# Layer 0 maxima ahead of the last layer 1 parts, and the first chunk's row factors spread by TensorE, in a two-layer graph attention kernel

## The edit

In the AB phases the layer 0 maxima move ahead of the last feature group's split and of one high part. What is left of the last split (its second half) and two of the high parts are put into the first step as events `LS` and `HI`, and `order_first` is the sequence of that step, with the tiles of layer 0 placed earlier in it. In phases A and AB the row factors of the first chunk come to `Rb` by four transposes on TensorE and a copy on ScalarE, and no longer through DRAM; the later chunks still come from DRAM. `split_features` and `high` move out of `features` and take `ph` as an argument; their bodies are unchanged.

```diff
--- before.py
+++ after.py
@@ -52,6 +52,22 @@
 
 
 
+
+    def order_first(do_l):
+        events = []
+        for h in range(H):
+            a = [("A", i) for i in (range(8), range(8, 12), range(12, 16), ())[h]]
+            g = [("G", h, i) for i in range(G)]
+            load = [("L", 2, h)] if do_l else []
+            if h == 0:
+                events += a[0:4] + [("LS", NC - 1)] + [g[0], a[4], ("HI", NC - 2), a[5], g[1], ("HI", NC - 1), a[6]]
+                events += load + [g[2], a[7], g[3], ("EB", h)]
+            elif h < H - 1:
+                events += [a[0], a[1], g[0], g[1], a[2]] + load + [g[2], a[3], g[3], ("EB", h)]
+            else:
+                events += [("EA",), g[0], g[1]] + load + [g[2], g[3], ("X1", 0), ("EB", h)]
+        return events
+
     def order(do_a, do_b, do_l):
         events = []
...
@@ -76,7 +92,7 @@
 
 
     def vector_order(kind, events):
-        work = [e for e in events if e[0] in ("A", "G", "X1")]
+        work = [e for e in events if e[0] in ("A", "G", "X1", "LS", "HI")]
         own = compared(kind)[0]
         out_order = []
@@ -86,7 +102,7 @@
                     out_order += [("N", nxt[1], nxt[2]), e, ("S", nxt[1], nxt[2])]
                 else:
                     out_order += [e]
-            elif e[0] == "X1":
+            elif e[0] in ("X1", "LS", "HI"):
                 out_order += [e]
             elif ("N", e[1], e[2]) not in out_order:
...
@@ -98,7 +114,7 @@
 
     step_a = order(1, 0, 1)
     STEP_A_FIRST, STEP_A, STEP_A_END = step_a, step_a[:4] + [("X1", 1)] + step_a[4:], [("X1", 0)]
-    STEP_AB, STEP_AB_NO_LOAD, STEP_B = order(1, 1, 1), order(1, 1, 0), order(0, 1, 0)
+    STEP_AB_FIRST, STEP_AB, STEP_AB_NO_LOAD, STEP_B = order_first(1), order(1, 1, 1), order(1, 1, 0), order(0, 1, 0)
     NR = CRING
 
     ctx = ExitStack()
...
@@ -270,7 +286,7 @@
             for ph in range(1, B):
                 features("AB", ph)
                 for c in range(NC):
-                    steps("AB", STEP_AB if ph < B - 1 or c < NC - 2 else STEP_AB_NO_LOAD, ph, c)
+                    steps("AB", STEP_AB_FIRST if c == 0 else STEP_AB if ph < B - 1 or c < NC - 2 else STEP_AB_NO_LOAD, ph, c)
             features("B", B)
             for c in range(NC):
@@ -357,7 +373,6 @@
                         load_rb(ph - 1, 0, h)
                 if kind != "B":
                     store_rows(kind, ph, 0)
-                    load_rb(ph, 0, H)
                 if kind == "A":
                     turn_mask(1)
                 for c in range(NC):
@@ -625,6 +640,8 @@
                     if both and t >= 2:
                         low(t - 2)
                 exps(0)
+                act.wait_ge(S["rb_spread"], ph + 1)
+                nc.scalar.activation(Rb[:, H, :], accB[:, 0, :], ACT.Copy).then_inc(S["rb_made"], 1)
                 scale_features(0)
                 move_rows(kind, ph, 0)
                 for t in range(1, NC):
@@ -767,6 +784,16 @@
                         last = nc.tensor.matmul(misc_ps[:, 0:COLS[L]], ysums[:, kc:kc + 1].to_broadcast([P, P]),
                                                 WT[L][:, kc, :], start=kc == 0, stop=kc == KC - 1)
                     last.then_inc(S["misc_done"], 1)
+
+                def spread_rows():
+
+                    pe.wait_ge(S["exp_ready"], 2 * layer_index(ph, 0) + 2)
+                    if kind == "AB":
+                        pe.wait_ge(S["b_moved"], H * NC * (ph - 1) + 1)
+                    for k in range(CH):
+                        last = nc.tensor.transpose(accB[:, 0, k * P:(k + 1) * P],
+                                                   R[:, H, k:k + 1].to_broadcast([P, P]), ident[:, :])
+                    last.then_inc(S["rb_spread"], 1)
 
                 def turn_rows(L):
...
@@ -803,6 +830,7 @@
                     feats(0, t)
                 turn_max(0)
                 mean(0)
+                spread_rows()
                 turn_rows(0)
 
             def steps(kind, events, ph, c):
...
+            def split_features(ph, t, halves=(0, 1)):
...
-                def split_features(t, halves=(0, 1)):
...
@@ -991,24 +1019,22 @@
                     move_features(3)
                     maxima(1)
                     shifted(1)
-                    split_features(0)
+                    split_features(ph, 0)
                     mean(1)
                     for t in range(1, NC - 1):
-                        split_features(t)
-                        high(t - 1)
-                    split_features(NC - 1, [0])
-                    high(NC - 2)
+                        split_features(ph, t)
+                        high(ph, t - 1)
                     if not both:
-                        split_features(NC - 1, [1])
-                        high(NC - 1)
+                        split_features(ph, NC - 1)
+                        high(ph, NC - 2)
+                        high(ph, NC - 1)
+
                 if kind != "B":
                     maxima(0)
                     shifted(0)
+                    if both:
+                        split_features(ph, NC - 1, [0])
                     mean(0)
-                    if both:
-
-                        split_features(NC - 1, [1])
-                        high(NC - 1)
                     wait_alone(dve, S["misc_used"], misc_before_layer(kind, ph, 0) + 3)
 
             def steps(kind, events, ph, c):
@@ -1016,10 +1042,19 @@
                 vec, act_ = compared(kind)
                 before = compares_before(kind, n)
                 for e in vector_order(kind, events):
+                    if e[0] == "LS":
+                        split_features(ph, e[1], [1])
+                        continue
+                    if e[0] == "HI":
+                        high(ph, e[1])
+                        continue
                     if e[0] == "A":
                         j = e[1]
+                        if j == 0 and c == 0:
+                            dve.wait_ge(S["rb_made"], ph + 1)
+                        elif j == 0:
+                            dve.wait_ge(rb_in[H], 16 * ((NC - 1) * ph + c))
                         if j == 0:
-                            dve.wait_ge(rb_in[H], 16 * n + 16)
                             for r in range(ROWS):
                                 dve.wait_ge(mask_in[r], 16 * n + 16)
                         if j % 2 == 0:
```

More of the change, by code:

```diff
@@ L207, in gat_two_layers @@
             a_moved a_den a_rec a_sum x1_ready mean_added b_moved b_sum b_den x2_ready
-            out_done rows_out rb_in0 rb_in1 rb_in2 rb_in3 rb_in4 passed""".split()
+            out_done rows_out rb_in0 rb_in1 rb_in2 rb_in3 rb_in4 rb_spread rb_made passed""".split()
         S = {n: sem(n) for n in names}
@@ L885, in mean_variance, with high @@
                 last.then_inc(S[f"mv_ready{L}"], 1)
+            def split_features(ph, t, halves=(0, 1)):
+                js = slice(CH * t, CH * t + CH)
+                i = NC * (ph - 1) + t
+                raw = S1[:, js, :].rearrange("p j (h e) -> p (j h) e", h=H)[:, :, 0:CF]
+                parts = Sw[:, js, :, :, :].rearrange("p j h a e -> p (j h) a e")
+                if 0 in halves:
+                    if t == 0:
+                        dve.wait_ge(S["ones_ready"], ph)
+                        dve.wait_ge(S["exp_ready"], 4 * ph)
+                        dve.wait_ge(S["x2_ready"], H * NC * (ph - 1) + 1)
+                    else:
+                        dve.wait_ge(S["sw_ready"], i)
+                    ws = wv[:, js, :].rearrange("p j h -> p (j h)").unsqueeze(2)
+                    nc.vector.tensor_tensor(split, raw, ws.to_broadcast([P, CH * H, CF]), ALU.mult)\
+                        .then_inc(S["s_made"], 1)
+                    dve.wait_ge(S["s_made"], i + 1)
+                    nc.vector.tensor_copy(parts[:, :, 0, :], split).then_inc(S["s_chain"], 1)
+                    dve.wait_ge(S["s_chain"], 3 * i + 1)
+                    nc.vector.tensor_tensor(split, split, parts[:, :, 0, :], ALU.subtract)\
+                        .then_inc(S["s_chain"], 1)
+                if 1 in halves:
+                    dve.wait_ge(S["s_chain"], 3 * i + 2)
+                    nc.vector.tensor_copy(parts[:, :, 1, :], split).then_inc(S["s_chain"], 1)
+                    dve.wait_ge(S["s_chain"], 3 * i + 3)
+                    nc.vector.tensor_tensor(parts[:, :, 2, :], split, parts[:, :, 1, :], ALU.subtract)\
+                        .then_inc(S["sw_ready"], 1)
+            def high(ph, t):
+                dve.wait_ge(S["n_made"], NC * (ph - 1) + (t + 1))
+                nc.vector.tensor_copy(Sv[:, CH * t:CH * t + CH, :, 0, :].rearrange("p j h e -> p (j h) e"),
+                                      S1[:, CH * t:CH * t + CH, :]
+                                      .rearrange("p j (h e) -> p (j h) e", h=H)[:, :, 0:CF])\
+                    .then_inc(S["n_high"], 1)
             def features(kind, ph):
```

## What the kernel has to compute

```python
# layer 0: one head of 256
h = relu(layernorm(x)) @ W0.T
e = leaky_relu((h @ a_src)[:, :, None] + (h @ a_dst)[:, None, :], 0.2)
alpha = softmax(where(adj == 0, -1e9, e), axis=-1)
x = x + einsum('bij,bjo->bio', alpha, h)
# layer 1: four heads of 64
f = (relu(layernorm(x)) @ W1.T + b).reshape(B, N, H, c)
logits = leaky_relu(s_src[:, :, None, :] + s_dst[:, None, :, :], 0.2)   # per head
probs = softmax(where(adj == 1, logits, -9e15), axis=2)
x = x + einsum('bijh,bjhc->bihc', probs, f).reshape(B, N, H * c)
```

## Baseline

| what | before |
|---|---|
| time, median of three runs | 2893.46 us |
| the profiled execution's own time | 2893.4 us |
| its span | 2891.3 us |
| TensorE matmul busy | 2507.4 us (87%) |
| VectorE busy | 2008.3 us (69%) |
| ScalarE busy | 1631.4 us (56%) |
| GpSimd busy | 1367.9 us (47%) |
| TensorE idle before the turned maximum (L757), until VectorE's `d_part` (L904) | 71.5 us in 9 waits, the longest 10.0 |
| TensorE idle before layer 0 tiles (L821), until VectorE's tile (L1027) | 71.4 us in 32 waits, the longest 8.9 |
| TensorE idle before layer 1 groups (L840), until VectorE's bits (L1096) | 65.2 us in 29 waits, and 46.3 in 7 of phase B |
| TensorE, 589.0 to 599.0 us | 0.09 us busy, granted clock 0.73 |
| TensorE, 599.0 to 609.5 us | 2.98 us busy, granted clock 0.50 |
| TensorE, 609.5 to 612.5 us | 2.96 us busy, granted clock 0.50 |
| TensorE, 612.5 to 615.5 us | 3.00 us busy, granted clock 0.73 |
| TensorE, 615.5 to 636.0 us | 20.50 us busy, granted clock 1.00 |
| TensorE, 636.0 to 677.0 us | 40.71 us busy, granted clock 1.00 |
| comparison on ScalarE (L649), 128x512 | 721 ns, x1728 |
| comparison on VectorE (L1072), 128x512 | 629 ns, x320 |
| layer 0 tile on VectorE (L1027), 128x512 | 838 ns, x512 |

### Profiler output for the unedited kernel

How to read it: one execution, slowest core, us unless ns; L and a number is a source line. 1 busy time by engine, 2 the same in 40 slices (tenths; PEclk the granted TensorE clock), 3 DMA queues, 4 the chain that set the end, 5 groups by cost and what they waited for, 6 DMA issues and landing times. The chain is left out here.

```text
span 2891.3 us, 56693 instructions
## 1 busy us (share of the span) xinstructions
PE 2507.4 (87%) x22166; PEld 2256.3 (78%) x22166; DVE 2008.3 (69%) x3326; ACT 1631.4 (56%) x3058; POOL 1367.9 (47%) x1757
## 2 busy tenths in 40 slices
PE   4986999979998899979999699997999979996686
PEld 3875888768887788858888588885888868885686
DVE  1557776686667676776776777768777587766996
ACT  4026665565555655656556555566556565653564
POOL 2113554545544345553555444453555535544566
PEclk9998999989999899989999899998999989998898
DMA  7641333223342134322433213341343223200010
GB/s 130 75 52 29 60 68 57 40 37 63 64 54 50 30 64 66 45 48 36 65 63 45 54 31 68 64 64 29 61 68 56 41 38 56 49 16 23 16 42 19
DMA packets 197737, 147.26 MB, mean 51 GB/s; under 512 B 143072, under 2 KB 144224, under 8 KB 197472
## 3 DMA queue, kind: packets, MB, share of 16 engines
q1 hardware_dynamic: 179040, 110.07, 16.0%
q0 software_dynamic: 18432, 33.56, 14.0%
HBM read 193.60 MB, written 50.66 MB: 84 GB/s over the span
## 5 line engine op out<-in xcount | busy, mean ns | idle before, releaser
L649 ACT ACTIVATE shared<-Rb,w 128x512 int8<-128x512 f32 x1728 | 1083.7, 721 | 362.0 <-DVE shared L1092 358.5
L821 PE MATMUL accA<-S,shared 128*128 128x257 f32 x4096 | 975.9, 391 | 75.0 <-DVE shared L1027 71.4
L840 PE MATMUL accB<-Sw,shared 128*128 128x195 bf16 x7680 | 977.3, 250 | 70.9 <-DVE shared L1096 65.2
L821 PEld LDWEIGHTS accA<-S,shared 128*128 128x128 f32 x4096 | 772.8, 194 | 184.8 <-DVE shared L1027 83.4
L846 PE MATMUL accB<-Sv,shared 128*128 128x130 f16 x7680 | 764.1, 223 | 0.0
L840 PEld LDWEIGHTS accB<-Sw,shared 128*128 128x128 fp8e4 x7680 | 640.7, 98 | 121.7 <-issue 83.1
L1027 DVE SCALAR_TENSOR_TENSOR shared<-Rb,w,mask 128x512 f32<-128x512 f32 x512 | 421.8, 838 | 387.3 <-PE accA L821 341.5
L846 PEld LDWEIGHTS accB<-Sv,shared 128*128 128x128 fp8e4 x7680 | 577.8, 99 | 0.9
L468 POOL TENSOR_SCALAR shared<-shared 128x260 f32<-128x260 f32 x128 | 130.3, 1018 | 721.9 <-ACT shared L691 721.8
L1092 DVE TENSOR_TENSOR shared<-shared,mask 128x512 uint32<-128x512 uint32 x432 | 329.0, 762 | 191.6 <-ACT shared L649 149.0
L1096 DVE TENSOR_TENSOR shared<-shared,mask 128x512 uint32<-128x512 uint32 x512 | 396.7, 775 | 8.9
(11 more groups left out here) (103 smaller groups left out, 2393.9 us busy)
## 6 DMA issues: line engine op xcount, KB each, us to landing
Rb<-R_dram SPq DMA_DIRECT2D x160, 256.0 KB, 3.5
adj_bytes<-in_adj POOLq DMA_DIRECT2D x128, 256.0 KB, 5.3
xb<-in_x SPq DMA_DIRECT2D x32, 512.0 KB, 3.9
out<-xb SPq DMA_DIRECT2D x32, 512.0 KB, 2.8
mask<-adj_bytes SPq DMA_TRANSPOSE x128, 4.4
shared<-in_W SPq DMA_DIRECT2D x2, 256.0 KB, 2.9
R_dram<-R_rows SPq DMA_DIRECT2D x8, 32.0 KB, 1.8
a_cols<-in_a SPq DMA_DIRECT2D x8, 0.2 KB, 11.4
```

The costliest lines, as they stand in the source:

```text
L649: last = nc.scalar.activation(cmp[:, slot, jj // 2, of_pair(jj % 2, 0, CI)], Rb[:, h, :], ACT.Sign, bias=w[1][:, JG * g + jj, h:h + 1], sc ...
L821: last = nc.tensor.matmul(accA[:, k, 0:F + 1], tiles[:, j % RING, k * P:(k + 1) * P], S0[:, j, 0:F + 1], start=j == 0, stop=j == NJ - 1)
L840: nc.tensor.matmul(acc[:, bank, col:col + NS], bits[:, g % BRING, 1, jj // 2, of_pair(jj % 2, k * P, P)], Sw[:, j, h, :, :].rearrange("p a ...
```

## Measured

New time over old: 1.0066, so slower.

The changed kernel took 2913.32 us (median of four runs, 2912.85 to 2915.78) against 2894.75 us of the kernel before (2893.43 to 2896.14): 18.6 us more, a ratio of 1.0066 with a 95% interval of 1.0048 to 1.0083. The span of its profiled execution is 2910.7 us, against 2891.3.

A forecast was written before the change was run, and what follows sets the result against it. The prediction took TensorE to be starved where the change acts. About 2 to 3 us lost per phase, less the first phase's gain, gave 7 x 2.2 - 4 = +11 us, 2904 us; range 2880 to 2920 us.

The forecast's parts named there:

- The main cause: First step of each AB phase: late high parts delay rest, low part, scaling and first comparison, so TensorE idles 6.9 us.
- The first tile of the step: Start of the first step: TensorE gets its first tile near 603.3 us, 6.2 us earlier in each of seven phases.
- The first comparison on ScalarE: First step: comparisons begin near 623.6 us, where before they began at 611.82.
- the chain: First step: second high part ends near 616.3 us, then rest 2.2, low part 1.1, scaling 1.9 and 1.9, comparison 2.5.
- The hole: First step: TensorE runs dry near 620.9 us and idles 6.9 us, until 627.7.
- The half clock behind the hole: TensorE after its idle time in the first step: half clock may cost up to 2 us.
- The delay at the step's end: Before layer 1's last four groups: the copy of the layer 0 sums delays the next chunk by about 1.4 us.
- The sum of these at the second step's first tile: Each of seven phases: about 2 to 3 us lost in all, taken as 2.2 us.
- The first phase: Start of the run: the missing DRAM trip gives about 4 us, once.
- The strongest way to the other side: First step: low parts arrive some 3 us earlier than chained, the hole shrinks to 3 us, time near 2880 us.

The follow-up runs named there:

- the run with the old order of tiles: The changed kernel with four layer 0 tiles in each head again, the last four ahead of the last head's groups; 2936.82 us.
- The three experiments on the changed kernel: The changed kernel with split and high parts ahead of the tiles (2874.26 us), scaling ahead of the low parts (2884.00), or the old tile order (2936.82).

## Afterwards

### Why the prediction was right in its direction and short in its size

The prediction was 2904 us, a loss of about 11 us, within 2880 to 2920; the kernel took 2913.32, a loss of 18.6 us against a run of the kernel before that took 2894.75.

The main cause is the one that it named. In each of the seven AB phases the last two high parts of layer 1 moved from ahead of the first step into it, behind tiles and groups on VectorE. GpSimd's rests wait for them, ScalarE's low parts for those, and ScalarE's first comparison stands behind the low parts in ScalarE's queue. In the second AB phase it started at 622.23 us where it had started at 611.82, though the step itself had begun 8.7 us earlier (600.82 for 609.54). TensorE ran out of work and idled 8.59 us there, and 7.3 to 8.6 us in the seven phases. With the half split and the high parts moved ahead of the step's tiles and all else left as changed, the kernel took 2874.26 us instead of 2913.32: 39 us, more than the whole loss. With only the 3.4 us of scaling of layer 0 features taken out from between the low parts and the comparison, the hole shrank to 5.22 us and the time to 2884.00 us.

Point by point:

- The first tile of the step was to reach TensorE 6.2 us earlier. It was 7.9, because VectorE's half split took 4.9 us (593.51 to 598.36) instead of the 6.7 that was carried over from the old trace: its cast took 0.70 us instead of 2.55, as GpSimd's rest, during which it had started in the old order, was over by then (593.27).
- The first comparison on ScalarE was forecast near 623.6 us, behind the high parts, the rest, the low part and the scaling, and came at 622.23, in a trace that is 0.8 us ahead: within 0.6 us of the chain. That it came so near is luck, as two errors cancelled: VectorE began 1.7 us sooner, and four of its own comparisons took 3.60 us instead of 1.67 beside GpSimd's rest.
- The hole was forecast at 6.9 us and was 8.59. TensorE had started sooner and lost less to the clock, so it also ran dry sooner, at 617.76 (618.6 with the 0.8 us) for the 620.9 forecast; it resumed at 626.35 (627.2) for 627.7. An earlier start of TensorE's work is worth nothing while the item that ends the hole keeps its time.
- The half clock behind the hole was given "up to 2 us" and not put into the sum. It cost 2.6 us: the tile took 3.59 us for 1.8 and the group behind it 3.06 for 2.3. This is the term of the sum that was mis-sized most. The page "TensorE: Matmul & The Clock Gate" of the Trainium skill, section "What's actually happening", has it that "the default state is throttled, and activity releases the throttle"; the trace agrees, with a granted clock of 0.50 for 5.3 us behind the idle stretch.
- The delay at the step's end was to be 1.4 us, and was put down to the copy of the layer 0 sums ahead of the last head's groups. It was 1.56 us, with 0.2 us back at the next step's first tile, so the size was near, but the copy that TensorE waited for was another. The tiles that had covered ScalarE's copy of the layer 1 sums of the head before (669.70 to 671.08 us) had moved away, and TensorE took up the last head's groups at 671.22, right behind that copy; the copy of the layer 0 sums had begun at 670.95 and held up none of them. In the run with the old order of tiles, where the last four stand there again, the wait is gone.
- The sum of these at the second step's first tile was 4.4 us in the phase looked at, against 2.2 forecast. Over the seven phases it came to 20.9 us, 3.0 each. In the phase looked at, 4.4 us had become 2.7 by the next maxima (349.26 us for 346.61), since the next features part ran at a higher clock, as the last section shows.
- The first phase was to gain 4 us, without DRAM on the way. The first tile reached TensorE at 62.47 us instead of 66.36, and the reduction that ends the phase came 3.5 us earlier.
- Nothing was forecast for the last phase, where the last split is now whole before the high part that used to stand between its halves. It took 1.9 us more (242.6 for 240.7 us from its maxima to the end). The third low part there came 2.0 us later after the maxima, 2706.17 - 2668.10 = 38.1 us for 36.1, but the first comparison behind the low parts only 0.2 us later (41.4 for 41.2). The three experiments on the changed kernel have the same order in the last phase and took 242.1, 240.3 and 240.9 us for it, so the order alone does not make the 1.9 us; its cause stays open.

The strongest way to the other side was, by the prediction, that the low parts come some 3 us sooner than chained. They did not in the changed kernel; in the run that let the comparison start 3.4 us sooner the time was 2884.00 us, a little below the kernel before, so that this was indeed the length that decided between gain and loss.

The range held because the parts of the sum that were read from the old trace were right to 2 us each, and because two of their errors cancelled. What the prediction did not see is how good one part is alone: the kernel before with only the factors spread by TensorE took 2866.88 us, 26 us less than the kernel before and 46 less than with the whole change.

### What to carry to other kernels

Work that is moved "behind the start" has to be followed to the last engine that waits for it, and through the order of that engine's own queue: here a 0.7 us cast on VectorE (the last high part), put 10 us later (614.79 for 604.36), held back a comparison on ScalarE that did not use its result. When a change has several parts, price each one alone; here the part that took DRAM out of the path was worth 26 us and the reordering beside it lost 46. If items cannot move, look at what stands idle in a queue ahead of them: two scaling groups put into ScalarE's wait brought back 29 us with no other edit.

### What the runs showed of the hardware

Operations of VectorE change their length by a factor of two and more with what GpSimd does beside them, so a duration carried over from the old schedule is not safe once things move. Four comparisons on VectorE took 1.67 us alone and 3.60 us while GpSimd's rest ran; the cast of the split took 2.55 us in the kernel before and 0.70 in the changed one; four tiles took 2.74 us alone and 6.57 us beside two rests. The two casts, in the kernel before beside the rest that had started first, and then in the changed one:

```profile
591.89 3.00 POOL L437 TENSOR_TENSOR shared<-shared,Sv 128x1040 f32<-128x1040 f32 x1 [3.90 <-DVE Sv L971]
592.89 2.55 DVE L957 CAST Sw<-shared 128x1040 bf16<-128x1040 f32 x1
```

```profile
594.78 0.70 DVE L932 CAST Sw<-shared 128x1040 bf16<-128x1040 f32 x1
```

The clock also gave something back. At the start of the next features part, the same 5.2 us stretch, beginning with the same turned activations, in the kernel before and then in the changed one (from:to us, its length, TensorE busy, granted clock, DMA share, GB/s):

```profile
888.60:893.80 5.20, 5.09 (x17) 0.69 0.00 0
```

```profile
892.20:897.40 5.20, 5.11 (x25) 1.00 0.00 0
```

The granted clock there was 0.69 before and 1.00 after, though both had idled 2.32 us just ahead of it. Sixteen feature matmuls took 5.41 us in the one and 3.73 us in the other. So the same idle time ahead of the same matmuls was followed by either clock. Phases of one and the same kernel differ too: those of the kernel before took between 346.2 and 349.4 us. What decides the clock in each phase, and how much of that spread it makes, stays open.
